# The hand-over from the memory gate to self attention: the order of the last instructions on four engines

## The diff under test

Four programs of the gate's tail are put in another order; no instruction is added or left out. GpSimd's last step is written out (its loop ends one step earlier) and inverts the next phase's first rows ahead of block 6. VectorE normalises these rows ahead of `scale_fused(NB - 2)` and takes their low part ahead of `fuse(NB - 1)`. TensorE turns them in the middle of the last gate, between its half on the rows and its half on the weighted memory, and ScalarE takes the high part ahead of the last tanh.

```diff
--- before.py
+++ after.py
@@ -1422,10 +1422,17 @@
                 norm.invert(pool, u - 1)
 
             def tail():
+                bring_rows(NB)
+                bring_context(NB)
+                following.split(pool, NB - 1, zeroed)
                 front.norm.invert(pool, 0)
+                norm.invert(pool, NB - 2)
                 norm.invert(pool, NB - 1)
 
-            sweep(pool, head, step, tail)
+            head()
+            with pool.Fori(1, NB - 1) as u:
+                step(u)
+            tail()
 
         @block.tensor
         def _(pe):
@@ -1497,7 +1504,7 @@
                 pe.matmul(out, sh, ml, start=False, stop=False, skip_group_check=True)
                 return pe.matmul(out, sl, mh, start=False, stop=stop, skip_group_check=True)
 
-            def gate(t):
+            def gate(t, between=lambda: None):
                 pe.wait_ge(x_split, t + 1)
                 pe_wait_free(pe, ring2, "gt", t)
                 pe.matmul(psum[:, ring2.bank("gt"), :], core.col("ident"), wide(core.col("bgate"), 1, BT),
@@ -1506,6 +1513,7 @@
                     for c in range(DC):
                         gate_part(k, c, (xh, xl), False)
                 pe.wait_ge(ring2.empty_of("ct"), ring2.drained("ct", t))
+                between()
                 for k in range(BT):
                     for c in range(DC):
                         done = gate_part(k, DC + c, (ct_h, ct_l), c == DC - 1)
@@ -1532,8 +1540,7 @@
             def tail():
                 turn_prob(NB - 1)
                 weigh(NB - 1)
-                gate(NB - 1)
-                front.turned.transpose(pe, 0)
+                gate(NB - 1, lambda: front.turned.transpose(pe, 0))
 
             sweep(pe, head, step, tail)
 
@@ -1584,8 +1591,8 @@
             def tail():
                 keep(ring2, "pt", pt[:, :, :], psum[:, ring2.bank("pt"), 0:BLK].rearrange("p (k t) -> p k t", k=BT), NB - 1)
                 keep(ring2, "ct", ct_h[:, :, :], banked(ring2, "ct"), NB - 1, ct_high)
+                front.turned.high_of_bank(act, 0)
                 gate(NB - 1)
-                front.turned.high_of_bank(act, 0)
 
             sweep(act, head, step, tail)
 
@@ -1656,10 +1663,10 @@
                 front.norm.stats(dve, 0)
                 fuse(NB - 2)
                 split_weighted(NB - 1)
+                front.norm.normalise(dve, 0)
                 scale_fused(NB - 2)
-                front.norm.normalise(dve, 0)
+                front.turned.low_of_bank(dve, 0)
                 fuse(NB - 1)
-                front.turned.low_of_bank(dve, 0)
                 scale_fused(NB - 1)
 
             head()
```

## The computation

```python
def _L1_xattn_ref(hidden_states, memory, W_mem, W_gate, b_gate, norm_w):   # memory gate
    memory_proj = jnp.einsum('bme,de->bmd', memory, W_mem)
    scores = jnp.einsum('bnd,bmd->bnm', hidden_states, memory_proj) / jnp.sqrt(jnp.float32(D))
    attn = jax.nn.softmax(scores, axis=-1)
    memory_context = jnp.einsum('bnm,bmd->bnd', attn, memory_proj)
    gate_input = jnp.concatenate([hidden_states, memory_context], axis=-1)
    gate = jax.nn.sigmoid(jnp.einsum('bnf,df->bnd', gate_input, W_gate) + b_gate)
    fused = hidden_states + gate * memory_context
    return _rmsnorm(fused, norm_w)
...
    # _L2_xattn_ref, self attention: vm picks one of two experts for each token
    x = rms_norm(hidden_states, ln_in_w)
    mixed = jnp.where(vm, x @ v_qkv, x @ l_qkv)
    q, k, v = jnp.split(mixed, 3, axis=-1)
    ...
    q, k = apply_rotary(q, k, position_ids, l)
    ctx = sdpa(q, k, v, causal=True)
    attn_out = jnp.where(vm, ctx @ v_dense, ctx @ l_dense)
```

## The kernel as it stood

| what | value |
|---|---|
| time, median of 3 | 1158.74 us |
| the profiled execution: its own time, its span | 1156.9 us, 1155.1 us |
| busy in the span: PE, DVE, ACT, POOL | 92%, 63%, 47%, 36% |
| GpSimd's last weight split of the gate ends | 394.97 us |
| last gate of the memory gate on TensorE (L1503 to L1498), start of the first and of the last matmul | 398.68, 402.21 us |
| turning of self attention's first rows (L403, 8 transposes) | 404.32 us, 1.09 us long |
| ScalarE's high part (L458, 4 activations) | 405.02 us, 1.57 us long |
| VectorE's low part (L468, 4 operations) | 406.63 us, 1.63 us long |
| `fuse` of block 7 on VectorE, start of gc to end of its mean | 404.18 to 406.72 us |
| GpSimd's tables of self attention (L1776 to L1771) | 409.28 to 411.87 us |

### Its profile

The page is one execution under the profiler, slowest core; times in us unless marked ns, Lnnn a source line. Parts: engine busy times, 40 slices in busy tenths (PEclk is TensorE's granted clock), DMA queues, the critical chain, the costliest instruction groups (busy, mean ns, idle before and its releaser), DMA issues.

```text
span 1155.1 us, 32726 instructions
## 1 busy us (share of the span) xinstructions
PE 1061.4 (92%) x12664; PEld 945.6 (82%) x12664; DVE 725.6 (63%) x1434; ACT 544.2 (47%) x1073; POOL 419.4 (36%) x598
## 2 busy tenths in 40 slices
PE   4999999999989889999978885999979999999998
PEld 3899999899988767777645553999958999998998
DVE  4655544576648877888847883666526545555675
ACT  3665555522234335546447773332336556663231
POOL 3633343211125435243336774332135444332000
PEclk8999999999989989999989997999989999999999
DMA  7212321400000000000001114111113322211000
GB/s 245 48 46 54 75 53 45 117 9 6 15 19 27 21 3 3 3 2 3 20 1 48 56 57 137 43 47 47 38 42 80 76 55 64 54 45 38 27 18 28
DMA packets 56705, 52.40 MB, mean 45 GB/s; under 512 B 4552, under 2 KB 49168, under 8 KB 56528
## 3 DMA queue, kind: packets, MB, share of 16 engines
q1 hardware_dynamic: 54784, 47.21, 15.2%
q0 software_dynamic: 1632, 4.46, 1.1%
q10 hardware_dynamic: 240, 0.06, 0.0%
HBM read 26.28 MB, written 8.65 MB: 30 GB/s over the span
## 4 chain that ended last, share of the span: by engine, by line
PE 66%; issue 15%; POOL 6%; DVE 5%; ACT 3%; DMA 2%; POOLq 1%; SPq 0%; ACTq 0%; DVEq 0%
PE psum L498 18%; PE psum L500 16%; PE psum L499 16%; PE psum L607 4%; PE psum L990 3%; PE psum L971 2%; PE psum L403 2%; POOL p_e L559 1%; PE psum L2225 1%; POOL p_turned_qk L1749 1%; POOL w_l L310 1%; PE psum L2506 1%; DMA p_vals<-p_staged 1%; PE psum L964 1%; DVE p_inv L578 1%
## 5 line engine op out<-in xcount | busy, mean ns | idle before, releaser
L559 POOL TENSOR_TENSOR p_e<-p_e,p_inverse 128x1024 f32<-128x1024 f32 x48 | 91.4, 1904 | 207.5 <-DVE p_inverse L555 207.5
L539 DVE TENSOR_REDUCE p_top<-psum 128x16 f32<-128x1024 f32 x64 | 78.2, 1222 | 136.2 <-PE psum L971 125.5
L498 PE MATMUL psum<-p_xh,w_h 128*128 128x256 f32 x512 | 145.3, 284 | 2.2 <-ACT p_keys L1072 1.7
L500 PE MATMUL psum<-p_xh,w_l 128*128 128x256 f32 x512 | 144.5, 282 | 0.0
L499 PE MATMUL psum<-p_xl,w_h 128*128 128x256 f32 x512 | 144.4, 282 | 0.0
L616 ACT ACTIVATE p_pt<-psum 128x512 f32<-128x512 f32 x128 | 69.6, 594 | 77.3 <-PE psum L607 77.3
L498 PE MATMUL psum<-w_h,p_hid_h 128*128 128x256 f32 (+1 forms) x358 | 103.4, 289 | 0.3 <-DVE x L2608 0.3
L500 PE MATMUL psum<-w_h,p_hid_l 128*128 128x256 f32 (+1 forms) x358 | 100.8, 281 | 0.0
L499 PE MATMUL psum<-w_l,p_hid_h 128*128 128x256 f32 (+1 forms) x358 | 100.6, 281 | 0.0
L498 PEld LDWEIGHTS psum<-p_xh,w_h 128*128 128x128 f32 x512 | 97.3, 190 | 3.6 <-ACT p_keys L1072 2.1
L1320 ACT ACTIVATE p_hid<-psum 128x512 f32<-128x512 f32 x64 | 38.3, 599 | 128.3 <-PE psum L500 128.3
(11 more groups left out here) (275 smaller groups left out, 3080.8 us busy)
## 6 DMA issues: line engine op xcount, KB each, us to landing
p_vals<-p_staged SPq DMA_DIRECT2D x64, 256.0 KB, 4.8
w_raw<-in_w SPq DMA_DIRECT2D x24, 256.0 KB, 3.8
w_raw<-in_w SPq DMA_DIRECT2D x8, 536.0 KB
w_raw<-in_w SPq DMA_DIRECT2D x8, 384.0 KB, 3.4
sorted_in<-x SPq DMA_DIRECT2D x17, 128.0 KB, 2.1
sorted_out<-x SPq DMA_DIRECT2D x17, 128.0 KB, 1.7
raw_w<-in_w SPq DMA_DIRECT2D x4, 512.0 KB, 6.9
out<-x SPq DMA_DIRECT2D x8, 256.0 KB, 2.1
```

The source lines that it names most:

```text
L498: pe.matmul(out, sh, mh, start=start, stop=False)
L500: return pe.matmul(out, sl, mh, start=False, stop=stop)
L539: dve.tensor_reduce(self.top[:, k, :], self.scores(k), AX.X, ALU.max).then_inc(self.top_done, 1)
L559: pool.tensor_tensor(self.e[:, k], self.e[:, k], wide(self.inverse[:, k, :], 2, SEQ), ALU.mult)\
```

## Expected

One chain (rows normalised, turned, split, multiplied) was taken to decide, then VectorE and GpSimd. Products start 3.5 us earlier, some 3.4 us are left: 1158.7 - 3.4 = 1155.3 us, with 1153.0 to 1158.0 holding it 8 times in 10.

## Measured

About level: a run takes 0.16% less time than it did.

The kernel after the change takes 1156.74 us (median of 20 runs, 1154.05 to 1159.41) against 1158.63 us before (20 runs, 1156.25 to 1162.15): ratio 0.9984, 95% interval 0.9976 to 0.9992, so 0.9 to 2.8 us saved, 1.9 us in the middle. The forecast was 1155.3 us, 3.4 us saved. The profiled execution took 1156.78 us with a span of 1155.0 us, which is no shorter than the one of before (1155.1 us): one pair of executions doesn't show the gain at the end, and where it goes is the question of this study. In that pair the execution of before is a quick one, 1.7 us under its median, while that of after is at its median.

What follows compares the result with a forecast made beforehand.

Steps and rivals of the forecast that it cites:

- engine-by-engine sum: Hand-over to self attention: products start 3.5 us earlier, GpSimd's second rotary sum at about 413.7 instead of 417.10; some 3.4 us left.
- normalising after the weighted split: Gate's tail: VectorE normalises self attention's first rows when the weighted memory's split ends, at 400.1 instead of 402.88 us.
- late fuse of block 7: Gate's tail: block 7's fuse moves from 404.18 to 404.9, so its scaling starts near 409.0 instead of 408.34 us.
- the loops after it keep their length: Loops behind self attention's head, cross attention included: their length stays unchanged, so the 3.4 us reach the end.
- ahead of the rotated rows: Self attention's head: TensorE waits again at about 411 to 413.7 us, before the rotated rows.
- the way to the other side: Self attention's head: TensorE waits, loses its clock, and the later fuse adds to that; 1159.5 us or a little over.
- TensorE's faster clock adds nothing: Self attention's head: VectorE and GpSimd are the limit behind the products, so TensorE's faster clock adds nothing to the 3.4 us.

## Afterwards

### Why the prediction was right, and where it was not

The direction was right and the time lies inside the range of 1153.0 to 1158.0 us, 1.4 us above the forecast of 1155.3: a gain of 3.4 us was forecast, and 1.9 us were measured.

**The main cause.** The change makes self attention's first rows ready about 3 us sooner, because GpSimd inverts them first: with that inverse alone put back the kernel took 1159.66 us against 1158.89 us before in the same series, with the whole change 1156.74 against 1158.63 us. Up to self attention's first division that gained 2.66 us, or 3.48 us with the clock up throughout, and 1.9 us arrive at the end. In the two profiled executions the rest goes where TensorE's granted clock falls from 2.4 to 1.2 GHz: in self attention's head (0.82 us) and in cross attention, some 180 us later, which took 2.79 us longer after the change. That the clock costs time there is shown: with eleven filler matmuls (nobody reads their result) in each step of cross attention, which kept the clock up in its loop, the new order took 1152.28 us and the old one 1156.01 us, each less than without them. That the falls are why 1.9 us arrive and not 3.4 isn't shown: these two times are 3.7 us apart, but give or take 1.8 us.

**The engine-by-engine sum held up to the products and the tables.** Forecast and measured, in us: normalising after the weighted split 400.1 and 400.15; products from 404.1 and 404.23, for 407.62 before; scaling of block 7 from 409.0 and 409.05; GpSimd's tables until 412.6 and 412.58; its second rotary sum from 413.7 and, as the second half of 412.56 to 415.04, 413.8. The inverse was forecast for 398.6 us and was there at 399.35, still ahead of VectorE's need. The late fuse of block 7 was rightly set against the gain.

**The step that failed: "the loops after it keep their length".** Cross attention, untouched by the change, took 117.83 us in the profiled execution of before and 120.62 us in that of after: its steps are 13.41 us long with the clock up, and the four that the loop's three falls touched were 13.80 to 14.53 us; before, the clock was 1.00 in those places. The 2.94 us by which its rows came sooner were 0.15 us at its end. It is no property of the new order alone: the kernel before with four fillers a step, which did not hold the clock, took 120.92 us there as well, and the kernel before with fillers only in self attention's head, and none added in this stage, 121.93 us. So the profile of before was a lucky one for that stage (it took 1156.9 us, against a median of 1158.63), and a profile with a clock of 1.00 through a loop with waits on TensorE was taken for the rule. With the falls in the loop out of the way the old order gained 0.18%, 2.1 us, and the new order went from 0.9984 to 0.9953 of before, 3.6 us.

**A step left out of the sum: the wait for GpSimd's tables.** The products ended at 410.05 us, as they should, but next in TensorE's program stand two small products of GpSimd's tables, which were ready at 412.58 us. The prediction named a wait "ahead of the rotated rows" and a lost clock only as the way to the other side, and put nothing of it into the likeliest sum. The clock was 0.53 from 412.2 to 415.6 us. With that wait filled by eleven matmuls the clock stayed at 1.00 and the stretch up to the first division took 38.25 instead of 39.07 us: 0.82 us. It isn't lost in each run: the new order with fillers added only in cross attention waited 2.67 us in the same place, had a clock of 1.00 there and took the same 38.25 us.

**Half right: "TensorE's faster clock adds nothing".** In the new order it is true that VectorE and GpSimd set the pace behind the products. But in the old order the slow products (granted clock 0.50) were what they waited for. With nine fillers ahead of those products in the old order (and one wait of TensorE moved ahead of them, which didn't delay them), the stretch up to the first division went from 41.73 to 39.52 us; with the clock up in both orders it is 39.52 against 38.25 us. So up to 2.2 us of the local 3.5 us is the clock, and 1.3 us is the earlier start. With the earlier start the fall there was gone as well: under these products the clock was at the lower level for part of the time in all three profiles of the old order without fillers there, and at 1.00 in all five of the new order with GpSimd's inverse first. For the whole kernel those fillers brought nothing that could be measured (0.9998, 0.9988 to 1.0008).

**On the clock.** The traces show its two levels, and that it falls after waits of TensorE, in some executions and not in others: with the wait of 2.7 us for GpSimd's tables the same head of self attention had a clock of 0.57 for 412 to 416 us in one execution and 1.00 in another. The Trainium skill, TensorE: Matmul & The Clock Gate, Part 1: The HAM clock gate, says that the throttled state is the default and that activity releases it, and that how many matmuls run throttled at a kernel's start is "run-variable", as the window it looks at is free-running. The traces show the same variation in the middle of a kernel.

**What stays open.** Whether rows that come sooner meet more falls in cross attention by the nature of the new order, or whether that was the luck of a few executions. In ten profiles the stage took 117.5 to 121.9 us. Of the eight without the eleven fillers, the two in which the rows reached the stage last, at 589.87 and 590.23 us, took 117.83 and 118.47 us in it, and the six in which they reached it at 586.67 to 588.35 us took 120.62 to 121.93 us, two of these six in the old order; so the falls may go with the time of arrival and not with the order, but eight executions of eight kernels don't settle it. The clock's price was larger in the new order (3.6 against 2.1 us), but it is known to about 1.7 and 1.1 us either way, and fillers in the old order's hand-over gained 2.2 us there and nothing at the end. No run tells these apart.

### What to carry to other kernels

A gain made early in a kernel may not survive every later stage whose TensorE has waits: look at the granted clock of those stages in more than one execution before their length is taken as fixed, and try to fill their waits (here worth 3.6 us in the new order, twice the change itself). When the first user of a result is brought forward, read on in that engine's program to its next wait: here it was for small tables of another engine, and it became 2.68 us of idle time. An order that an engine off the critical path keeps, GpSimd's two tiny inverses, can decide the whole hand-over.

### What the runs showed of the hardware

- How much of a run is at the lower clock differs between executions of one kernel, and its times fall into groups with it: after the change, runs with a mean granted clock of 0.982 or 0.984 took 1154.05 to 1155.41 us, those of 0.975 took 1159.1 and 1159.41 us. The mean alone doesn't order them: eight runs at 0.978 took 1155.6 to 1156.92 us, four at 0.979 and 0.981 took 1157.84 to 1158.6 us.
- A loop in which TensorE is busy for 80.01 of 98 us, and idle for at most 0.68 us at a time, still lost the clock in places; four more 512-column matmuls in each 13.41 us step didn't hold it, eleven did, and none of the steps grew.
- A step of cross attention touched by a fall was 0.39 to 1.12 us longer than its 13.41 us in the kernel after the change, and 2.27 us longer in the longest fall of all (about ten us, in the kernel after the change with self attention's wait filled).
- The stage's first step took 11.84 us in the one profile in which the clock didn't fall in it, and 12.75 to 13.62 us in the nine in which it did.
